# Two causal stages of a language-model block: another order where they meet, and one bank and one copy for a pair's weighted sums

## The diff under test

It has two parts. The first is where the stages meet. On VectorE the gate's weights and the first pair's factor come ahead of the last convolution, the last copy of values and a sum of logits. On ScalarE the first pair's third exponentials come ahead of the last relu and the copies of the third expert. On GpSimd the first weighing comes ahead of the last bias addition and the last gate product. The second part concerns every pair: the sums of expert 2 go to the same bank as those of experts 0 and 1, and ScalarE copies all three with one instruction. The semaphore of VectorE's copy goes with it, and the weighted sums no longer wait for the residual of the pair before; the projection, which still writes the other bank, does.

```diff
-        q_yd = sem("p_y_copied_dve")
...
-        pY1 = psS[:, 0, 0:P]
+        pY1 = psC[:, 2 * P:3 * P]
...
             # GpSimd
-            pairs(stages2, -1, U + 4)
+            pairs(stages2, -1, U + 2)
...
-            def stages3(s, b, on):
-                if on(0):
-                    p_weigh(s, b)
-
-            pairs(stages3, -1, U + 4)
+            p_weigh(0, 0)
+            add_bias(U - 1, 1)
+            gate(U - 1, 1)
+            for u in range(1, U):
+                p_weigh(u, u % 2)
...
             # ScalarE
             def p_ytcopy(u, b):
                 wait(act, q_pv, u + 1)
                 wait(act, q_pr, u - 1)
-                act.activation(p_yt[b][:, 0, :], pY0, ACT.Copy).then_inc(q_yt, 1)
+                act.activation(p_yt[b][:].rearrange("p a n -> p (a n)")[:, 0:3 * P], psC[:, 0:3 * P], ACT.Copy).then_inc(q_yt, 1)
...
             p_exp(0, 0, 1)
+            p_exp(0, 0, 2)
+            p_relu(U - 1, 1)
             p_thirdcopy(U - 1, 1)
-            p_relu(U - 1, 1)
-            p_exp(0, 0, 2)
...
             # VectorE
-            def p_ytcopy(u, b):
-                wait(dve, q_pv, u + 1)
-                wait(dve, q_pr, u - 1)
-                dve.tensor_copy(p_yt[b][:, 1, 0:P], pY1).then_inc(q_yd, 1)
-
...
             p_max(0, 0, 2)
-            p_conv(U - 1, 1)
             gate_weights(0)
+            p_weigh(0, 0)
             p_max(1, 1, 0)
             p_vcopy(U - 1, 1)
+            p_conv(U - 1, 1)
             p_logits(U - 2, 0)
...
-                if on(1):
+                if s > 1 and on(1):
                     p_weigh(s - 1, 1 - b)
...
-                if on(2):
-                    p_ytcopy(s - 2, b)
...
             # TensorE
             def p_pv(u, b):
                 wait(pe, q_pd, 2 * u + 2)
-                if u == 0:
-                    pe.wait_ge(q_qe, 3 * U)
-                    pe.wait_ge(q_q2, 4 * U)
-                    pe.wait_ge(q_cv, 2 * U)
                 wait(pe, q_yt, u)
-                wait(pe, q_yd, u)
-                wait(pe, q_o, u)
...
             def p_project(u, b):
                 wait(pe, q_yt, u + 1)
-                wait(pe, q_yd, u + 1)
+                if u == 0:
+                    pe.wait_ge(q_qe, 3 * U)
+                    pe.wait_ge(q_q2, 4 * U)
+                    pe.wait_ge(q_cv, 2 * U)
                 wait(pe, q_o, u)
```

## The computation

```python
gate = softmax(relu(x @ Wg1 + bg1) @ Wg2 + bg2)
top_w, top_i = top_k(gate, 2); top_w = softmax(top_w)
q, k = x @ Wqk + bqk                       # split into 3 experts of 64 channels
for e in range(3):
    ve = x @ Wv[e] + bv[e]
    if e == 0: qe = conv_over_positions(qe, conv_w) + conv_b
    if e == 1: ke, ve = concat(ke, glob), concat(ve, glob)   # masked out by the causal mask
    att = softmax(mask(qe @ ke.T / sqrt(64)))
    ys.append(att @ ve)
combined = stack(ys) * w_e                 # w_e: the gate's weight of expert e, 0 if not in the top 2
h = h + combined @ Wp + bp
```

## Where the time went without the edit

| what | value |
|---|---|
| median of 3 runs | 251.57 us (251.2 to 252.24) |
| profiled execution: its time, its span | 250.04 us, 248.3 us |
| TensorE busy | 214.0 us (86%) |
| VectorE busy | 190.2 us (77%) |
| ScalarE busy | 154.1 us (62%) |
| GpSimd busy | 127.6 us (51%) |
| TensorE busy from 205 to 212 us | 3.89 of 7.00 us |
| TensorE busy from 239 us to the end | 5.01 of 9.30 us |

### Its profile

How to read it: one execution, slowest core, us unless ns; L and a number is a source line. 1 busy time by engine, 2 the same in 40 slices (tenths; PEclk the granted TensorE clock), 3 DMA queues, 4 the chain that set the end, 5 groups by cost and what they waited for, 6 DMA issues and landing times.

```text
span 248.3 us, 6405 instructions
## 1 busy us (share of the span) xinstructions
PE 214.0 (86%) x2120; PEld 149.2 (60%) x2120; DVE 190.2 (77%) x618; ACT 154.1 (62%) x439; POOL 127.6 (51%) x160
## 2 busy tenths in 40 slices
PE   4916785999999999999999888796999994999983
PEld 4703343555666666666666554445999992677662
DVE  7845869899798999999998756129689688778861
ACT  0200355677988988898988886302776777575520
POOL 6789887565676777554442145015346333422420
PEclk9975559569999999999999999999999999999999
DMA  3664022111211222110000000100000000021111
GB/s 77 206 142 76 3 51 32 16 34 18 50 34 33 37 46 50 34 36 17 18 5 15 18 17 18 34 17 0 0 3 1 3 0 1 0 66 33 36 62 63
DMA packets 11435, 8.72 MB, mean 35 GB/s; under 512 B 3143, under 2 KB 10987, under 8 KB 11404
## 3 DMA queue, kind: packets, MB, share of 16 engines
q0 software_dynamic: 3024, 3.25, 7.1%
q1 hardware_dynamic: 7388, 4.58, 6.7%
q10 hardware_dynamic: 992, 0.51, 0.8%
HBM read 4.98 MB, written 1.77 MB: 27 GB/s over the span
## 4 chain that ended last, share of the span: by engine, by line
PE 47%; POOL 16%; DVE 14%; ACT 10%; issue 9%; DMA 4%; POOLq 0%; ACTq 0%; DVEq 0%
PE psB L1632 6%; PE psS L1697 5%; PE psT L1919 4%; PE psS L1643 4%; POOL word L433 3%; PE psT L1660 3%; PE psD L1674 3%; POOL qks L548 3%; ACT qks L710 3%; PE psS L1999 2%; PE psAC L1617 2%; POOL word L443 2%; POOL et L646 2%; PE psT L1661 2%; DVE nmx L1182 2%
## 5 line engine op out<-in xcount | busy, mean ns | idle before, releaser
L1182 DVE TENSOR_REDUCE nmx<-psS 128x4 f16<-128x512 f32 x48 | 32.9, 685 | 5.1 <-PE psS L1643 5.0
L548 POOL TENSOR_TENSOR qks<-unit,qks 128x384 f16<-128x384 f32 x16 | 14.8, 925 | 35.5 <-ACT qks L710 35.5
L725 ACT ACTIVATE et<-psT 128x512 f32<-128x512 f32 x48 | 28.7, 598 | 3.5 <-PE psT L1661 2.6
L715 ACT ACTIVATE qkt<-psB 128x512 f16<-128x512 f16 x48 | 28.8, 600 | 3.0 <-PE psB L1632 2.7
L443 POOL DMA_INDIRECT word<-pos_type_d,ids_c x15 | 24.5, 1636 | 3.4 <-issue 3.1
L1617 PE MATMUL psAC<-wi_f,xt 128*128 128x288 f32 x64 | 24.0, 506 | 1.4 <-ACT xt L676 1.4
L646 POOL TENSOR_TENSOR et<-et,p_fc 128x768 f32<-128x768 f32 x8 | 11.8, 1469 | 20.6 <-DVE p_fc L1522 20.6
L1632 PE MATMUL psB<-ident_h,qks 128*128 128x128 f16 x192 | 19.8, 228 | 2.2 <-POOL qks L548 1.3
L1674 PE MATMUL psD<-et,vaug 128*32 128x128 f32 x384 | 18.4, 290 | 0.1
L433 POOL DMA_INDIRECT word<-in_word_emb,ids_w x16 | 16.3, 1021 | 4.2 <-issue 3.2
L1660 PE MATMUL psT<-nmt,mm_lhs 64*128 64x128 f16 x192 | 17.1, 225 | 1.1 <-ACT et L725 0.6
(11 more groups left out here) (221 smaller groups left out, 599.0 us busy)
## 6 DMA issues: line engine op xcount, KB each, us to landing
hb<-h1t SPq DMA_DIRECT2D x16, 96.0 KB
out<-sq SPq DMA_DIRECT2D x8, 192.0 KB, 2.0
wi_f<-in_w_in SPq DMA_DIRECT2D x1, 288.0 KB
word<-in_word_emb,ids_w POOLq DMA_INDIRECT x16, 3.1
word<-pos_type_d,ids_c POOLq DMA_INDIRECT x15, 3.7
pos_type_d<-pos_type ACTq DMA_DIRECT2D x1, 192.0 KB, 3.2
w_f<-in_w_qk SPq DMA_DIRECT2D x1, 192.0 KB
wi_r<-in_w_in SPq DMA_DIRECT2D x2, 70.9 KB
```

The source lines that it names most:

```text
L715: act.activation(qkt[b][:, g, :, :].rearrange("p a n -> p (a n)"), trb, ACT.Copy).then_inc(s_qkt, 1)
L725: act.activation(et[b][:, 2 * g:2 * g + 2, :, :].rearrange("q j p c -> q p j c"), psT[:, :, 0:2 * P].rearrange("q p (j c) -> q p j c", j=2 ...
L1182: dve.tensor_reduce(dst, psS[:, :, 0:2 * P].rearrange("q p (j c) -> q p j c", j=2), AX.X, ALU.max, negate=True).then_inc(s_mx, 1)
```

## Expected

It took TensorE to bound the loop over pairs and VectorE to set the pace at the stages' meeting. Gains of 1.25 us there and 0.65 us at the end summed to 1.9 us, giving 249.6 us, range 248.7 to 250.8.

## Measured

The edit saved 1.1% of the run time.

| | before | after |
|---|---|---|
| median | 251.56 us (251.2 to 252.24) | 248.9 us (247.99 to 249.13) |
| ratio, with 95% interval | | 0.9888 (0.9859 to 0.9917) |
| profiled execution: its time, its span | 250.04, 248.3 us | 248.96, 247.2 us |
| span's start to the first pair's first maximum | 201.18 us | 202.40 us |
| from there to TensorE's first transpose of the second pair (the meeting) | 12.58 us | 11.09 us |

The kernel became faster, by 2.1 to 3.5 us with the interval. The spans of the two profiles differ by only 1.1 us: in the profile after, TensorE's granted clock was low for a while near 171 us, long before the meeting, and all that follows stands 1.22 us later. So the two traces are compared here by stretches, counted from the first maximum of the first pair.

What follows compares the result with a forecast made beforehand.

Steps and rivals of the forecast that it cites:

- two terms: The forecast's sum: 1.25 us won at the meeting of the stages and 0.65 us at the end.
- no gain in the loop over pairs: Loop over pairs: TensorE busy 4.50 of 4.50 us with unchanged matrix work; lost vector copy and wider scalar copy lie beside it.
- the first factor near 206.1: Meeting, VectorE: the first pair's factor, made at 208.49 before, was expected near 206.1.
- about 3.5 us of displaced work: Meeting, VectorE: displaced copy, convolution, four maxima and two logit sums still pass before the copy of transposed weights.
- the predicted gain: Meeting: the copy of the transposed weights moves from 210.84 to 209.6, 1.25 us won.
- the gate's first addition: Meeting, VectorE: took 0.85 us beside GpSimd's bias addition, which moves behind the first weighing; about 0.4 us won.
- a limit that the prediction had named: Meeting: the gain of about 0.4 us at the gate's first addition counts only until ScalarE is free.
- the predicted 1.25: Meeting of the stages: 1.25 us won at VectorE's copy of the transposed weights.
- the wait of the last weighted sums: End: 0.75 us wait for the residual before them, caused by sharing one bank, goes; about 0.7 us is kept.
- the wider copy: End, ScalarE: the single copy grows from 0.38 us by half in width, perhaps 0.1 us.
- the predicted 0.65: End of the kernel: gain of 0.65 us in the sum, from the dropped residual wait less the wider copy.
- The same wait one pair earlier: One pair before the last: the dropped residual wait only turns into a wait for GpSimd.

## Looking back

### Why the prediction was right, with two terms too small

**The main cause.** The kernel became faster because the factor for the first pair's exponentials is made 2.66 us sooner where the two stages meet, of which 1.49 us survive, and because the weighted sums of a pair no longer wait for the residual of the pair before, which gives 0.83 us net. With the changed orders alone, the stretch from VectorE's first maximum of the first pair to TensorE's first transpose of the second pair (the meeting) fell from 12.58 to 11.09 us, and the kernel took 0.9923 (0.9899 to 0.9946) of the time before. With the wait for the residual put back into the changed kernel, the stretch from that transpose to the end grew by 0.99 us. That stretch repeats: it took 33.63 to 33.71 us in the profiles of all five kernels without the wait, and 34.54 and 34.56 us in the two with the wait and two copies. The times alone do not show this second gain: with the bank, the copy and the waits changed but the old orders, the kernel took 0.9989 (0.9956 to 1.0021) of the time before. The two stretches together are 2.32 us shorter, inside the measured 2.1 to 3.5 us.

**The loop is TensorE's.** The prediction expected no gain in the loop over pairs, since TensorE's matrix work is the same. TensorE is still busy for 4.50 of 4.50 us in the loop, and the vector copy that went, 0.29 us for each pair, bought no time by itself. A small part was missed: from the second pair's first transpose to the last pair's, the trace shows 25.72 us instead of 25.88. With the wait for the residual back it was 25.88 again, so this 0.16 us belongs to that wait too.

**The factor's gain is mostly paid back.** The prediction put the first factor near 206.1, which is 4.9 us after the first maximum, and let about 3.5 us of displaced work (a copy, the convolution, four maxima, two sums of logits) follow on VectorE before the copy of the transposed weights. Measured were 4.65 and 3.53 us. That is the step that made the sum come out: 2.66 us won at the factor are 1.48 at the copy. That VectorE's queue is the limit was shown by taking a piece out of it: with the last sum of logits moved behind that copy, the copy came 0.49 us and the second transpose 0.38 us sooner. The 3.53 us hold a wait of 0.15 us for GpSimd's gate product (the gate's hidden layer times its weights), which the predicted gain had left out, so the work itself was a little shorter than the 3.5 us counted; that these two cancel is luck.

**ScalarE's order is needed too.** With ScalarE's third exponentials back behind the copies of the third expert, VectorE stood 1.24 us before the factor and 1.18 of the 1.49 us were lost, though VectorE and GpSimd kept their new orders. GpSimd's order was put back only in part (the bias addition, 0.30 us), VectorE's not by itself.

**VectorE beside GpSimd.** The prediction read from the trace that the gate's first addition, 0.85 us, had been held up by GpSimd's bias addition, and counted 0.4 us. It takes 0.19 us without that neighbour. With the bias addition alone put ahead of the weighing again it took 0.86 us, the factor came 0.54 us later and the meeting cost 0.30 us more. Not all of the 0.67 us reaches the factor: without the neighbour VectorE waits 0.44 instead of 0.30 us for the gate's exponentials from ScalarE, a limit that the prediction had named. The term was right in kind and too small at the factor. The prediction also overlooked the gate's last multiplication, which had stood beside the gate product, had ended with it (207.30 against 207.25 us) and fell from 0.53 to 0.20 us. These two are the likely reason why the meeting gave 1.49 us and not the predicted 1.25; the addition's part is shown, the multiplication's was not tried by itself.

The Trainium skill, page "SBUF — State Buffer", section "SBUF: two separate sides", says that VectorE and GpSimd share one pair of ports, that an instruction of VectorE with two SBUF inputs and one of GpSimd that reads SBUF exclude each other, and that the one that comes second waits for the whole of the other. This case's trace agrees: the addition beside the bias addition ended with it, at 202.36 us against 202.31, and a sum of logits, which has one input, took 0.33 us beside the bias addition in the kernel after and 0.34 us with GpSimd idle in the kernel before.

**The end.** The prediction gave 0.75 us for the wait of the last weighted sums for the residual before them and took off 0.1 for the wider copy. The wait went completely, the copy grew from 0.38 to 0.49 us, and from the last pair's first transpose to the last residual it took 4.94 instead of 5.64 us, 0.70 less against the predicted 0.65. The same wait one pair earlier turned into one for GpSimd's weighing, as predicted: TensorE stood 0.72 us before the last pair's transposes. The single copy is no gain in itself: with the wait kept, one bank and one copy took 34.70 us to the end against 34.54 with two.

**What stays open.** The predicted 249.6 us is 0.7 above the measured median of 248.9, which lies near the low end of the predicted range of 248.7 to 250.8; the two stretches leave 0.3 of it unexplained, which is less than the interval's width. With the bank and the wait alone changed, so with the old orders, one profiled execution lost 1.28 us at the meeting to a granted clock of 0.50. Whether the old orders pay that in some of their executions, and the new ones less often, was not counted. Dropping the wait for the residual with expert 2's sums left in the old bank was not tried either, so that the move to the other bank was needed for it is argued and not shown.

### What to carry to other kernels

A critical result that is moved ahead pushes other work behind it on the same engine: the gain is what is left when the displaced work has passed, here 1.49 of 2.66 us. Before an accumulator is placed beside another one, look which wait the program takes for it: here moving one block to another bank and dropping the wait was worth 0.83 us, while the saved copy was worth nothing. A tiny instruction that ends together with another engine's long one is worth a look: the cure was to move the long one.

### What the hardware showed that was not expected

TensorE's granted clock fell between 170 and 175 us in six of the eight profiled executions (the kernels before and after and six variants of them, one execution each), in code that none of the edits touches. The busy time of that stretch, first in the kernel before, then in the kernel after:

```profile
170.00:175.00 5.00, 4.41 (x38) 4.17 (x38) 4.63 (x15) 1.80 (x4) 2.74 (x5) 1.00 0.00 0
```

```profile
170.00:175.00 5.00, 4.41 (x27) 4.17 (x26) 4.27 (x14) 0.85 (x2) 2.62 (x5) 0.66 0.00 0
```

In the second, part of the stretch ran at the lower of the two clock levels, 1.2 GHz (the granted clock is 0.50 from 171.5 to 173.5 us), and a pair of the first stage's matrix products took 0.63 us instead of 0.40. Before it, TensorE had waited 0.61, 1.25 and 0.59 us for VectorE, and it had waited just as long in the execution that kept its clock. The first pair's first maximum came at 201.16 and 201.18 us in the two executions without the fall and at 202.14 to 203.00 us in the six with it. The profile of the kernel before was one of the two; its 250.04 us lies below all its timed runs (251.2 to 252.24). So one profile of each kernel hid about 1.2 us of a difference of 2.7 us; stretches that are counted from the same event in both traces, behind the fall, do not.
